# Layer 0 attention: query projections a group earlier, outputs of the last step normalised at its start and projected one group later

**Profile.** One profiled execution on the slowest core, in us unless ns is written; L12 is line 12 of the kernel. 1 busy time (PEld: TensorE's weight loads), 2 busy tenths in 40 slices (PEclk: granted clock), 3 DMA queues, 4 the chain that ended last, 5 costly groups with the idle time before them and its releaser, 6 DMA issues. The chain is left out here.

```text
span 558.2 us, 7610 instructions; the slowest of 8 cores (551.2 to 558.2 us)
## 1 busy us (share of the span) xinstructions
PE 502.5 (90%) x2866; PEld 279.2 (50%) x2866; DVE 343.2 (61%) x566; ACT 266.3 (48%) x374; POOL 270.1 (48%) x166
## 2 busy tenths in 40 slices
PE   3978989999999999999999998967897778998997
PEld 1644444444444444444344443355663455555697
DVE  3675686677766766767677767256674676660322
ACT  2423444534544454354656253446363733445743
POOL 0342767686697669667676865032452201223000
PEclk9876999999999999999999998999899977999999
DMA  7210000110100001001001001042001949410000
GB/s 208 78 35 11 2 21 20 41 38 3 39 1 15 26 2 40 1 2 41 0 2 40 1 3 38 1 127 115 0 1 37 263 62 195 82 40 1 1 1 11
DMA packets 13192, 22.93 MB, mean 41 GB/s; under 512 B 5091, under 2 KB 8228, under 8 KB 13028
## 3 DMA queue, kind: packets, MB, share of 16 engines
q1 hardware_dynamic: 13156, 22.44, 15.8%
HBM read 17.44 MB, written 0.26 MB: 32 GB/s over the span
## 5 line engine op out<-in xcount | busy, mean ns | idle before, releaser
L596 POOL TENSOR_TENSOR psum_k<-psum_k,prob 128x1024 f32<-128x1024 f32 x90 | 215.5, 2394 | 93.3 <-DVE psum_k L753 60.5
L725 DVE TENSOR_REDUCE mx<-look 128x2 f32<-128x1024 f32 x123 | 150.6, 1224 | 81.0 <-PE look L890 81.0
L638 ACT ACTIVATE prob<-lane 128x1024 f32<-128x1024 f32 x128 | 124.7, 1022 | 152.4 <-PE lane L917 107.9
L940 PE MATMUL pv<-prob,c_all 128*64 128x512 f32 x512 | 125.7, 612 | 0.0
L890 PE MATMUL look<-k_lead,q_lead 64*128 64x512 f32 x246 | 61.3, 494 | 8.2 <-DVE mx L725 7.8
L940 PEld LDWEIGHTS pv<-prob,c_all 128*64 128x64 f32 x512 | 31.3, 137 | 63.4 <-issue 50.0
L890 PEld LDWEIGHTS look<-k_lead,q_lead 64*128 64x128 f32 x246 | 23.6, 188 | 74.3 <-DVE mx L725 49.1
L917 PE MATMUL lane<-q_lead,step_lead 64*128 64x512 f32 x256 | 52.4, 402 | 0.6 <-ACT prob L638 0.6
L917 PE MATMUL lane<-q_rest,step_lead 64*128 64x512 f32 x256 | 51.9, 395 | 0.0
L917 PE MATMUL lane<-q_lead,step_rest 64*128 64x512 f32 x256 | 51.8, 396 | 0.0
L1901 POOL TENSOR_SCALAR_AFFINE_SELECT prob<-prob 128x176 f32<-128x176 f32 (+2 forms) x32 | 13.8, 432 | 61.3 <-ACT prob L1867 61.3
(11 more groups left out here) (316 smaller groups left out, 701.7 us busy)
## 6 DMA issues: line engine op xcount, KB each, us to landing
w_all<-in_experts SPq DMA_DIRECT2D x9, 512.0 KB, 7.5
rb<-scratch_sums SPq DMA_DIRECT2D x16, 256.0 KB
kk<-k_head SPq DMA_DIRECT2D x4, 512.0 KB, 6.7
whole<-in_experts SPq DMA_DIRECT2D x3, 512.0 KB, 4.0
kk<-kr SPq DMA_DIRECT2D x1, 1536.0 KB, 10.2
cs<-in_cs SPq DMA_DIRECT2D x1, 1024.0 KB, 7.9
hidden<-in_hidden SPq DMA_DIRECT2D x1, 768.0 KB, 10.1
fkb<-in_fkb SPq DMA_DIRECT2D x1, 520.0 KB, 8.4
```

The costliest lines, as they stand in the source:

```text
L596: nc.gpsimd.tensor_tensor(total, total, prob[kt][:, :, :], ALU.add).then_inc(summed, 1)
L638: nc.scalar.activation(prob[kt][:, :, :], lane[kt % 2][:, :, :], ACT.Exp, scale=D0 ** -0.5).then_inc(exp_done, 1)
L725: nc.vector.reduce_max(mx[g % 2][:, x % 2, :, x // 2], look_of(g, x)[:, :, :], AX.X).then_inc(look_read, 1)
L940: ins = nc.tensor.matmul(pv[D0 * h:D0 * (h + 1), :], m.c_all[:, kt, :], prob[kt][:, h, :], start=(kt == 0), stop=(kt == NT - 1))
```

**Old kernel.**

| what | value |
|---|---|
| time, median of 3 runs | 562.95 us (562.42 to 564.38) |
| the profiled execution: its time, its span | 559.9 us, 558.2 us |
| spans of the 8 cores | 551.2 to 558.2 us; core 3 is the slowest |
| PE busy over the span | 502.5 us (90%) |
| DVE busy | 343.2 us (61%) |
| ACT busy | 266.3 us (48%) |
| GpSimd (POOL) busy | 270.1 us (48%) |
| PE busy from 100 to 300 us | 39.20 to 39.83 us in every 40 us |
| granted TensorE clock, mean over core 3's span | 0.963 |

**Reference program.**

```python
# x: (2, 1024, 128), 16 heads of 64
q = z @ wq @ fcq_w + fcq_b          # z is layernorm(x); k and v likewise
...
scores = jnp.einsum('bihd,bjhd->bhij', q, k) / scale
attn = jax.nn.softmax(scores, axis=-1)
out = jnp.einsum('bhij,bjhd->bihd', attn, v)
...
x = x + (out @ fco_w + fco_b)
# router of layer 0
logits = jnp.einsum('nh,eh->ne', layernorm(x), router_w)
probs = jax.nn.softmax(logits, axis=-1)
scores, expert_idx = jax.lax.top_k(probs, 2)
...
# then layer 1: attention with rotary part, mixture of experts
```

**Change tried.** A step's queries are projected in the last group three steps ahead, between its second score tile and its second look, in place of the first group two steps ahead; VectorE's part of a projection is an item of its own, e, so that it can stand behind the look. In the last step, n is the first item of the first group, and g stands in the third group in place of the second. The router's items R, X and P stand in the first group of the next step in place of the last group of a step, and their parts on ScalarE and VectorE follow.

```diff
--- before.py
+++ after.py
@@ -342,8 +342,8 @@
 STEPS = 2 * STEPS0
 LOOKS0 = 8
 AT_TURN, AT_LOGITS = QUADS0 + 1, QUADS0 + 2
-TURN_AT, ROOT_AT, NORMAL_AT, LEAD_AT, EXP_AT = 2, 12, 4, 7, 3
-STATISTICS_BEHIND = 8
+TURN_AT, ROOT_AT, NORMAL_AT, LEAD_AT, EXP_AT = 2, 14, 4, 10, 5
+STATISTICS_AT, REST_AT = 11, 11
 LAST = STEPS0 - 1
 SUMMED_LAST = NT - 2
 HALF = TPB
@@ -356,7 +356,8 @@
 def opening():
 
     looks = [("s",) + divmod(x, LOOKS0) for x in range(LOOKS_OPENING)]
-    return ([("q", 0, 0), ("H", 0, 0)] + looks[0:3] + [("q", 1, 0), looks[3], ("G", 0, 0), looks[4], ("G", 1, 0)]
+    return ([("q", 0, 0), ("e", 0, 0), ("H", 0, 0)] + looks[0:3] + [("q", 1, 0), ("e", 1, 0), looks[3], ("G", 0, 0), looks[4],
+                                                                    ("G", 1, 0)]
             + looks[5:8] + [("M", 0, 0), ("m", 0, 0), looks[8], looks[9]])
 
 
@@ -368,28 +369,35 @@
     else:
         looks = [divmod(LOOKS0 * (g + 1) + LOOKS_AHEAD + 2 * i + a, LOOKS0) for a in range(2)]
     looks = [("s",) + look for look in looks if look[0] < STEPS]
-    out = looks[0:1] + [("S", g, 2 * i), ("S", g, 2 * i + 1)]
+    out = [("n", n - 1, 0)] if i == 0 and g == STEPS - 1 else []
+    out += looks[0:1] + [("S", g, 2 * i), ("S", g, 2 * i + 1)]
+    if i == 3 and g + 3 < STEPS:
+        out.append(("q", g + 3, 0))
     if i == 1 and g < STEPS - 1:
         out.append(("a", g, 1))
     out += looks[1:2]
+    if i == 3 and g + 3 < STEPS:
+        out.append(("e", g + 3, 0))
     if i == 1 and 0 < g < STEPS - 1:
         out.append(("M", g + 1, 0))
-    if i == 0 and g + 2 < STEPS:
-        out.append(("q", g + 2, 0))
+    if i == 0 and g == 0:
+        out += [("q", 2, 0), ("e", 2, 0)]
     if i == 1 and j == 0 and n:
         out.append(("l", n - 1, 0))
     if i == 2 and g + 1 < STEPS:
         out.append(("m", g + 1, 0))
     if i == 2 and j == 0 and n:
         out.append(("r", n - 1, 0))
-    if i == 0 and j == 1 and n:
+    if i == 0 and j == 1 and n and g < STEPS - 1:
         out.append(("n", n - 1, 0))
-    if i == 1 and j == 1 and n:
+    if i == (2 if g == STEPS - 1 else 1) and j == 1 and n:
         out.append(("g", n - 1, 0))
-    if i == 3 and (n, j) == (AT_TURN, 0):
+    if i == 0 and (n, j) == (AT_TURN, 1):
         out.append(("R", 0, 0))
-    if i == 3 and n == AT_LOGITS:
-        out.append((("X", "P")[j], 0, 0))
+    if i == 0 and (n, j) == (AT_LOGITS, 1):
+        out.append(("X", 0, 0))
+    if i == 0 and (n, j) == (AT_LOGITS + 1, 0):
+        out.append(("P", 0, 0))
     for u in range(2 * i - VALUES_BEHIND, 2 * i + 2 - VALUES_BEHIND):
         if NT * g + u >= 0:
             out.append(("V",) + divmod(NT * g + u, NT))
@@ -783,13 +791,13 @@
             def beside(n, at):
                 if piece_of(n) is not None and at in (11, 13):
                     rest_of_piece(piece_of(n), (at - 11) // 2)
-                if n == AT_TURN and at == STATISTICS_BEHIND + 1:
+                if n == AT_TURN and at == STATISTICS_AT:
 
                     v.wait_ge(work_read, work_at[("R", 0, 0)] + 1)
                     block_statistics(nc, v, m, 0, 1)
                 if n == AT_LOGITS and at == 1:
                     invert_first()
-                if n == AT_LOGITS and at == NT:
+                if n == AT_LOGITS and at == REST_AT:
 
                     v.wait_ge(early_act, LEAD)
                     nc.vector.tensor_tensor(m.early_x[:, 1, :], work[:, :], m.early_x[:, 0, :].bitcast(F32), ALU.subtract
@@ -807,7 +815,7 @@
             nc.vector.memset(k_row[D0:D0 + 2, :].bitcast(F32), 1.0).then_inc(row_set, 1)
 
             for kind, g, x in order:
-                if kind == "q":
+                if kind == "e":
                     rest_of_query(g)
                 elif kind == "s":
                     largest(g, x)
```

**Predicted.** The prediction took TensorE as the limit in layer 0's attention, with gains only where it waits. It summed 2.4 + 1.0 + 2.0 - 0.8 = 4.6 us saved, giving 558.4 us, between 556.2 and 561.2 us.

**Outcome.** The edit hardly moved the run time (-0.39%).

| | before | after |
|---|---|---|
| time, median of 17 runs each | 563.39 us (561.89 to 613.11) | 560.84 us (559.13 to 562.68) |
| ratio after to before, 95% interval | | 0.9961 (0.9950 to 0.9973) |
| profiled execution: its time, its span | 559.9 us, 558.2 us | 559.13 us, 557.4 us |
| spans of the 8 cores | 551.2 to 558.2 us | 551.4 to 557.4 us |

The change makes the kernel faster by 0.39%, 2.2 us by the ratio (the two medians differ by 2.55 us), where 4.6 us had been forecast: the direction was right, the size was not. The profiled execution of before took 559.9 us, 3.5 us under the median of its kernel, so the two spans can't be subtracted. From here on the attention is compared step by step, core by core.

The account below looks back on a forecast made before the run.

Parts of the forecast that it names:

- The last step's wait: Last attention step: TensorE's wait for the normalised outputs that projection g needs goes whole, 2.4 us won on every core.
- The clock: Last step on core 3, the slowest: the clock no longer falls behind the wait, counted as 1.0 us won.
- The looks of the odd steps: Second group of seven odd steps: VectorE comes less late, so most of the looks' waits go, 2.0 us won.
- The router's work: Statistics of step 11 and router's subtraction of step 13 move into the loaded second group, 0.8 us lost.
- The other side: Router's items in the shared bank make g and looks wait, or clock falls elsewhere: about 565 us; slower had chance 0.05.

**Why the prediction was wrong in size.**

The main cause of what was measured: the last step's wait is gone, 2.4 us on every core, and the rest of the change gives back what it gains. The rest was forecast to win 1.2 us and won nothing. With the last step's part alone the attention is 2.5 us shorter than before; with all but that part it is unchanged (292.3 to 292.4 against 292.34 us, on cores whose clock held) and the time is 575.17 us where before took 574.88 us on the same chip.

**The last step's wait, 2.4 us.** The forecast had the wait of the projection g for the normalised outputs going whole. It did: step 15 fell from 21.29 to 18.86 us. The multiplication had taken 3.39 us against 1.22 us elsewhere. The sum that GpSimd was running then, timeline of the kernel before, core 3:

```profile
329.60 13.51 POOL L596 TENSOR_TENSOR psum_k<-psum_k,prob 128x1024 f32<-128x1024 f32 x5
```

It ends at 343.11 us and the multiplication at 344.19, 1.1 us behind it. The Trainium skill ("SBUF — State Buffer", SBUF: two separate sides) says that a VectorE operation with two SBUF inputs and a GpSimd operation that reads SBUF exclude one another for a whole instruction. This trace agrees, and so does the router's multiplication of 128x4 elements, which took 0.16 us in the kernel before and 1.75 us, to 0.02 us behind the end of a GpSimd sum, in the run with the square root back in its old place. No run took GpSimd's sum away, so the cause is argued and not shown.

**The clock, 1.0 us.** The forecast counted the fall of the clock behind that wait on core 3, the slowest, as won. It is won in the last step: there the wait costs 4.1 us with the fall and 2.4 us without, and both go. But the change made a new wait in step 12, behind which the clock fell to a mean of 0.57 for 4 us on three of the eight cores, 1.65 us each. In the profile of the change the fall didn't vanish; it moved. What decides whether it falls stays open: with the last step's part undone the same wait in step 12 lowered the clock on none of eight cores, and the last step's wait lowered it on four, where before had one. The forecast took 1.0 us from one core of one profile, and no run measures what the slowest core wins by it.

**The looks of the odd steps, 2.0 us.** The forecast had VectorE come less late to the second group of the odd steps. The mechanism was right, and so was the size: six waits of a look, in steps 3 to 13, went, 2.0 us together. It was a lucky size, as the row that it was read from waits 0.16 us, which over seven steps makes 1.1 us, and two waits of 0.68 us in steps 3 and 5 make up the rest. Steps 1 to 11 are 2.8 us shorter, as the 0.6 us that the square root used to cost in step 11 went too; with the root back in its old place they are 2.05 us shorter.

**The router's work, 0.8 us back.** This is the step that failed: "the statistics of step 11 and the router's subtraction of step 13 move into this loaded second group, which I put at 0.8 us back". It measured 2.9 us in steps 12 to 14, and 4.5 us on the three cores whose clock fell; counted against the 0.6 us that the root won in step 11 it is 2.3 us and 3.9 us. The statistics cost nothing: the second look of that group didn't wait. The subtraction held the bank that g needs, 1.19 us; with it and its copy one exponential earlier step 13 fell from 20.79 to 19.69 us. And the forecast left out a third move, the square root from behind the thirteenth exponential of its pair of steps to behind the fifteenth. In its new place it and its two table loads, 2.89 us of ScalarE, stand one exponential ahead of the copy of the new queries, VectorE waits 2.57 us for that copy with a filled look behind it in its order, and the next look waits 1.30 us. Step 12, with its smaller gaps, is 1.9 us longer than the 18.7 us of the steps that hold the same work and don't wait. With the root in its old place step 12 fell from 20.57 to 19.16 us; with VectorE's half of that projection put behind two looks, and the root left alone, it fell to 19.46 us; in both, 0.4 us of what is left is the 128x4 multiplication that ran beside GpSimd.

**The sum.** On a core whose clock holds: 2.43 for the last step and 2.84 for steps 1 to 11, less 2.88, makes 2.39 us (292.34 to 289.95 us, with one projection's 0.67 us added to the latter because it moved ahead of step 1). The mean over all eight cores of the two profiles goes from 292.5 to 290.6 us, 1.9 us, and the ratio of the times gives 2.2 us (1.5 to 2.8). With the root and the router's copy and subtraction each moved one or two exponentials earlier the attention is 4.1 us shorter than before, and on two other chips the kernel took 570.57 us against 574.15 us, and 570.93 us against 574.88 us, differences good to about 2 us at best. Of the forecast 4.6 us, 4.1 us were thus there to be had in the attention; three constants of the schedule gave 1.7 us of them away (289.95 against 288.21 us).

**The other side.** The forecast saw one way to a slower kernel: the router's items in the shared bank make g and the looks wait, and the clock falls elsewhere. Part of it happened. The bank made g wait, in step 13; the look of step 12 waited too, but for the square root by way of VectorE's order and not for the bank; and the clock fell there. It was priced at over 6 us together and cost 2.9 to 4.5 us.

What stays open is how the time of the slowest core comes about behind the attention, where the clock falls in some executions and cores of both kernels and not in others; single profiles can't be compared there to better than about 3 us.

**What to carry to other kernels.**

When an item moves in a schedule that several engines walk in one fixed order, price it on every engine, by what now stands right ahead of each hand-over: here a 2.9 us stretch of ScalarE made TensorE wait 0.63 us one group ahead of the projection's copy, and 1.30 us one exponential ahead of it. An item that waits in an in-order queue holds back the work behind it that was ready. A short wait of the bounding engine may also cost the clock behind it, so the same wait is worth 2.4 us on one core and 4.1 us on its neighbour; compare steps core by core before reading the total.

**What the runs showed of the hardware.**

- Behind a wait of 1.3 us (step 12) the granted clock fell on three of eight cores in the profile of after and on none of eight in the kernel without the last step's part, and behind a wait of 2.4 us (step 15) on one of eight in the profile of before and on four of eight in the kernel without the last step's part; each fall made the step about 1.65 us longer. The same wait on another core of the same execution left the clock at 1.00.
- A switch of ScalarE from the exponential to the square root and back cost two loads of 1.28 us and no visible gap beside them.
- VectorE's operations of two SBUF inputs took 3.4 us in place of 1.2 us at times while GpSimd was adding, the multiplication in before and the first sum in after. The same operation of 128x4 elements took 0.16 us in before and after and 1.75 us and 2.09 us in two kernels in which it started at another moment of GpSimd's sum; in the first of these it ended 0.02 us behind that sum.
